# An audio tower in one kernel: attention on 64x64 TensorE tiles, merged weights, biases through gates, late norms on two rounded parts, pooled sums folded on GpSimd

**Trace summary.** One profiled execution on the slowest core, in us unless ns is written; L12 is line 12 of the kernel. 1 busy time (PEld: TensorE's weight loads), 2 busy tenths in 40 slices (PEclk: granted clock), 3 DMA queues, 4 the chain that ended last, 5 costly groups with the idle time before them and its releaser, 6 DMA issues.

```text
span 226.1 us, 4342 instructions
## 1 busy us (share of the span) xinstructions
PE 203.0 (90%) x1304; PEld 159.9 (71%) x1304; DVE 181.3 (80%) x392; ACT 118.2 (52%) x192; POOL 93.8 (41%) x91
## 2 busy tenths in 40 slices
PE   7898995867799998999989899896999999999891
PEld 4354643754699887888878798785877888777670
DVE  4356879989778979799688877866389999989995
ACT  2001133355566666665756746568867558655800
POOL 7503305565667502874114445243232535253520
PEclk9999998599999999999999999999999999999969
DMA  4999501111021211111111111320113122321000
GB/s 118 344 378 348 80 0 36 34 34 35 4 36 31 37 27 26 30 30 30 30 24 30 30 29 31 69 40 1 28 26 69 36 41 60 68 46 22 20 17 17
DMA packets 41212, 13.51 MB, mean 60 GB/s; under 512 B 36753, under 2 KB 40977, under 8 KB 41197
## 3 DMA queue, kind: packets, MB, share of 16 engines
q1 hardware_dynamic: 39213, 12.32, 22.9%
q0 software_dynamic: 448, 0.67, 0.9%
q10 hardware_dynamic: 1536, 0.33, 0.7%
HBM read 7.15 MB, written 0.77 MB: 35 GB/s over the span
## 4 chain that ended last, share of the span: by engine, by line
PE 57%; DVE 20%; ACT 7%; issue 7%; POOL 4%; DMA 2%; SPq 1%; DVEq 0%; ACTq 0%; POOLq 0%
PE bank L1039 14%; PE bank L939 7%; PE bank L856 5%; PE bank L951 4%; PE bank L906 4%; PE bank L1027 4%; PE bank L960 3%; DVE rmax L708 3%; POOL Pn L406 3%; PE bank L884 2%; DVE rsum L723 2%; DMA x_sb<-in_x_dram 2%; PE bank L1040 2%; PE bank L892 2%; PE bank L925 2%
## 5 line engine op out<-in xcount | busy, mean ns | idle before, releaser
L406 POOL TENSOR_TENSOR Pn<-Ex,rrec 128x752 f32<-128x752 f32 x16 | 23.3, 1459 | 44.2 <-DVE rrec L725 36.6
L400 POOL TENSOR_TENSOR prod<-x_sb,wbc 128x752 f32<-128x752 f32 (+1 forms) x16 | 25.3, 1585 | 36.7 <-ACT wbc L502 35.0
L906 PE MATMUL bank<-G,XT 128*128 128x188 f32 x128 | 26.7, 338 | 2.3 <-DVE XB L719 1.6
L827 DVE TENSOR_REDUCE ysel<-x_sb 128x64 f32<-128x512 f32 x24 | 25.4, 1058 | 0.8
L906 PEld LDWEIGHTS bank<-G,XT 128*128 128x128 f32 x128 | 21.7, 198 | 5.7 <-issue 2.2
L939 PE MATMUL bank<-PT,XB 128*128 128x188 f32 x128 | 24.6, 335 | 0.3
L519 ACT COPY G<-bank 128x376 f32<-128x376 f32 x32 | 14.3, 472 | 18.9 <-PE bank L892 18.9
L1039 PE MATMUL bank<-wd_coarse,h_coarse 128*128 128x512 f32 x48 | 23.2, 484 | 0.7 <-POOL h_fine L467 0.7
L467 POOL TENSOR_TENSOR h_fine<-Hs,h_coarse 128x752 fp32r<-128x752 f32 x8 | 14.3, 1784 | 22.5 <-ACT h_coarse L548 16.5
L856 PE MATMUL bank<-x_sb,wscore 128*96 128x376 f32 x64 | 21.5, 480 | 0.9 <-DMA x_sb<-in_x_dram 0.9
L939 PEld LDWEIGHTS bank<-PT,XB 128*128 128x128 f32 x128 | 20.0, 189 | 2.3 <-issue 0.5
(11 more groups left out here) (121 smaller groups left out, 455.0 us busy)
## 6 DMA issues: line engine op xcount, KB each, us to landing
x_sb<-in_x_dram SPq DMA_DIRECT2D x8, 750.0 KB, 11.2
XT<-xnT SPq DMA_DIRECT2D x64, 23.5 KB, 1.9
XG<-xn_coarse SPq DMA_DIRECT2D x32, 23.5 KB, 1.9
XG<-xn_fine SPq DMA_DIRECT2D x32, 23.5 KB, 1.9
xq<-xn_coarse SPq DMA_DIRECT2D x16, 47.0 KB, 2.1
xq<-xn_fine SPq DMA_DIRECT2D x16, 47.0 KB, 2.1
hq<-hT SPq DMA_DIRECT2D x16, 47.0 KB, 2.1
wd_sb<-in_L_ffn_Wd_dram SPq DMA_DIRECT2D x2, 256.0 KB, 7.4
```

The costliest lines, as they stand in the source:

```text
L400: pool.tensor_tensor(prod[:, s, direct:2, :], x_sb[:, at(n * 2 + direct, 2 - direct), :], wbc[:, s, direct:2, :], ALU.mult).then_inc(s_pro ...
L406: pool.tensor_tensor(Pn[s][:, :, 0:NW], Ex[:, :, :], rrec[s][:, :].unsqueeze(2).to_broadcast([P, 16, NW]), ALU.mult).then_inc(s_pn, 1)
L827: nc.vector.tensor_reduce(ysel[:, j, :], z[:, j % 2, :, :].rearrange("p e c -> p c e"), AX.X, ALU.add).then_inc(s_ys, 1)
L906: mm(psS[:, b // 2, (b % 2) * G4:(b % 2 + 1) * G4], XT[s][:, b, :], G[s][:, :, b * NW:(b + 1) * NW], start=True, stop=True)
```

**Timings so far.**

| what | value |
|---|---|
| median of 3 runs | 229.08 us (227.75 to 229.83) |
| profiled execution | 227.92 us, span 226.1 us |
| PE busy | 203.0 us (90%) in 1304 matmul instructions |
| PE weight loads busy | 159.9 us (71%) |
| DVE busy | 181.3 us (80%) |
| ACT busy | 118.2 us (52%) |
| POOL busy | 93.8 us (41%) |
| granted TensorE clock, mean | 0.977 |
| DMA | 13.51 MB in 41212 packets |
| chain that ended last | PE 57%, DVE 20%, ACT 7%, issue 7%, POOL 4%, DMA 2% |

**Computes.**

```python
# x: (64, 64, 375); windows of 8 samples, 47 windows; D = 64, 8 heads of rank 32, 256 hidden, 8 experts
xp = x.reshape(B, F, nw, k).transpose(0, 2, 3, 1)
weights = softmax(einsum('bwkf,of->bwko', xp, w) + b, axis=2)
h = sum(xp * weights, axis=2)                       # (64, 47, 64)

n = layernorm(h)
q = einsum('btd,hrd->bhtr', n, Q); k = einsum('bud,hrd->bhur', n, K)
attn = softmax(einsum('bhtr,bhur->bhtu', q, k) / sqrt(64), axis=-1)
h = h + einsum('bhtd,hde->bte', einsum('bhtu,bud->bhtd', attn, n), VO)

H = gelu(layernorm(h) @ W1 + b1)
probs = softmax(H @ Wg + bg); assign = argmax(probs)
out = h + probs[assign] * (H @ Wd[assign] + bd[assign])
```

**Change tried.**

- Scores, G, context and the hidden layer's products run on 64-row pieces of the array, G, scores and context on 64x64 quadrants that follow each other in different rows and columns; all of these in fp32, with one merged matrix for G instead of a coarse and a fine one. The tokens of a quarter stand in one tile with the two batches of a pair swapped beside them, made by one product, and nothing is reloaded by DMA per step.
- The window scores of pairs 0 to 7 and of 8 to 31 are two groups instead of four; the selection product takes them in fp32 without the three parts. Pairs 16 to 31 get their weights through a DRAM tensor that a DMA spreads over the partitions. For rounds 6 to 11 GpSimd adds the two halves of each window before VectorE sums.
- A matrix that centres replaces the subtraction of the mean. The second layer norm's products take a coarse and a fine fp32r part, made on GpSimd and ScalarE.
- The logits come transposed, two expert tiles at a time; the argmax and the gates work on both. The expert bias is a product of the transposed gates with a block-diagonal matrix of the biases, added to the residual in PSUM. The experts' outputs are interleaved so that the eight values of a sum are neighbours.
- The order of work is written out without loops. In the steps a context is made three steps after its scores, with four buffers of G and of the exponentials; before it was one step and two buffers.
- A few matmuls on a tile of zeros stand among the early ones, as four did at the start before.

The core of the diff, the new functions:

```diff
+    EARLY = 8
+    FOLDED = (6, 7, 8, 9, 10, 11)
+    GROUPS = [(0, 2), (8, 6)]
...
+        def place(n, j):
+            pair = 2 * n + j
+            g = 0 if pair < 8 else 1
+            i = pair - GROUPS[g][0]
+            return pair, g, i // 4, i % 4
...
+            def spread_by_dma(n):
+                i = n - EARLY
+                _, _, s, tile = place(n, 0)
+                if i == 0:
+                    sp.wait_ge(s_wrows, 64)
+                after(sp, s_prodp, n - NWB + 1 if i >= NWB else 0)
+                for b2 in range(2):
+                    sp.dma_start(wb[i % NWB][b2 * F:b2 * F + F, :, :],
+                                 wrows[s - 2, tile:tile + 2, b2, :].unsqueeze(0).to_broadcast([F, 2, T])).then_inc(s_wb[i % NWB], 16)
...
+            def product(n):
+                after(pool, s_pool, n - 3)
+                if n >= EARLY:
+                    i = n - EARLY
+                    pool.wait_ge(s_wb[i % NWB], 32 * (i // NWB + 1))
+                    pool.tensor_tensor(prod[:, n % 4, :, :], x_sb[:, 2 * n:2 * n + 2, :], wb[i % NWB][:, :, :], ALU.mult).then_inc(s_prodp, 1)
+                    return
                 pool.wait_ge(s_wcp, n + 1)
+                pool.tensor_tensor(prod[:, n % 4, 1, :], x_sb[:, place(n, 1)[0], :], wbc[:, n % 2, :], ALU.mult).then_inc(s_prodp, 1)
...
+            def fold(n):
+                if n < EARLY:
+                    pool.wait_ge(s_prod, n + 1)
+                pool.wait_ge(s_prodp, n + 1)
+                v = prod[:, n % 4].rearrange("p j (w k) -> p (j w) k", k=WIN)
+                pool.tensor_tensor(v[:, :, 0:WIN // 2], v[:, :, 0:WIN // 2], v[:, :, WIN // 2:WIN], ALU.add).then_inc(s_fold, 1)
...
+            def split_tokens(n):
+                q, m = n - NQ, n - NQ + 1
+                pool.wait_ge(s_res, (q + 1) * QS)
+                after(pool, s_mean, n if m > 1 else 0)
+                h = hT[:, q * QP:(q + 1) * QP, :].rearrange("p r t -> p (r t)")
+                pool.tensor_copy(tok_coarse[:, :], h).then_inc(s_tokc, 1)
+                pool.wait_ge(s_tokc, m)
+                pool.tensor_tensor(tok_fine[:, :], h, tok_coarse[:, :], ALU.subtract).then_inc(s_tokf, 1)
...
+            def direct(n):
+                dve.wait_ge(s_wbc, 2 * n + 1)
+                after(dve, s_pool, n - 3)
+                nc.vector.tensor_tensor(prod[:, n % 4, 0, :], x_sb[:, 2 * n, :], psW(n, 0), ALU.mult).then_inc(s_prod, 1)
...
+            def window_sum(n):
+                if n < EARLY:
                     dve.wait_ge(s_prod, n + 1)
                 dve.wait_ge(s_prodp, n + 1)
+                v = prod[:, n % 4].rearrange("p j (w k) -> p j w k", k=WIN)
+                if n in FOLDED:
+                    dve.wait_ge(s_fold, FOLDED.index(n) + 1)
+                    v = v[:, :, :, 0:WIN // 2]
+                nc.vector.tensor_reduce(hT[:, 2 * n:2 * n + 2, :], v, AX.X, ALU.add).then_inc(s_pool, 1)
...
+            def max_sub(k):
+                dve.wait_ge(s_s, k * 2 + 2)
+                sS = psS.rearrange("p h (g u) -> p h g u", u=NW)
+                link(dve, nc.vector.tensor_reduce(rmax[:, :].rearrange("p (h g) -> p h g", h=2), sS, AX.X, ALU.max), s_max, k + 1)
+                after(dve, s_t, 2 * (k - 3))
+                nc.vector.tensor_tensor(Ex[k % 4][:, :, :, :, 0:NW].rearrange("p h g c u -> p h (g c) u"), sS,
+                                        rmax[:, :].rearrange("p (h g) -> p h g", h=2).unsqueeze(3).to_broadcast([P, 2, 8, NW]),
+                                        ALU.subtract).then_inc(s_sub, 1)
...
+            def mix(t):
+                q, b2 = t // 2, t % 2
+                R = psR[q % 2].rearrange("p (j b c) -> p j b c", j=3, b=2)
+                after(dve, s_out[t % 2], STORES * (t // 2))
                 for j in range(3):
+                    dve.wait_ge(s_y, t * 3 + (j + 1))
+                    link(dve, nc.vector.tensor_tensor(z[:, j % 2, :, :], psY[j].rearrange("p (c e) -> p c e", e=E),
+                                                      gate[:, 2 * j + b2, :].unsqueeze(1).to_broadcast([P, F, E]), ALU.mult),
+                         s_z, t * 3 + (j + 1))
+                    nc.vector.tensor_reduce(ysel[:, j, :], z[:, j % 2, :, :], AX.X, ALU.add).then_inc(s_ys, 1)
+                    if t == NT - 1:
+                        dve.wait_ge(s_ys, t * 3 + (j + 1))
+                        dve.wait_ge(s_yb, q + 1)
+                        nc.vector.tensor_tensor(osb[t % 2][:, j, :], ysel[:, j, :], R[:, j, b2, :], ALU.add).then_inc(s_last, 1)
+                    if t == 0 and j == 0:
+                        residual(NSTEP - 1)
+                    if j == 1 and t in MEAN_IN:
+                        centred(MEAN_IN[t])
+                if t < NT - 1:
+                    dve.wait_ge(s_ys, t * 3 + 3)
+                    dve.wait_ge(s_yb, q + 1)
+                    nc.vector.tensor_tensor(osb[t % 2][:, :, :], ysel[:, :, :], R[:, :, b2, :], ALU.add).then_inc(s_fin, 1)
...
+            def spread_weights(n, j):
+                pair, g, s, tile = place(n, j)
+                lo = 32 * tile
+                mm(psW(n, j), sel[lo:lo + 32, s, :], wexp[lo:lo + 32, g, :], start=True, stop=True).then_inc(s_wbc, 1)
...
+            def flip_x(k):
+                q, r0 = k // QS, 2 * (k % QS)
+                if k % QS == 0:
+                    pe.wait_ge(s_xn, q + 1)
+                    pe.wait_ge(s_swap[q], 32)
+                after(pe, s_gev, 2 * k)
+                for r in range(2):
+                    nc.tensor.transpose(psG[:, r, GW:GX_COLS],
+                                        XQ[:, q, r0 + r, :, :].rearrange("p s t -> p (s t)"), ident[:, :])
...
+            def make_g(k):
+                q, r0 = k // QS, 2 * (k % QS)
+                for c2 in range(2):
+                    for a in range(2):
+                        c = 2 * a + c2
+                        for h2 in range(2):
+                            last = mm(psG[h2 * F:h2 * F + F, a, c2 * G4:(c2 + 1) * G4],
+                                      qk[a * F:a * F + F, c * P + h2 * F:c * P + h2 * F + F],
+                                      XQ[a * F:a * F + F, q, r0:r0 + 2, :, 0:NW].rearrange("p r s t -> p (r s) t"), start=True, stop=True)
+                        if c2 == 1:
+                            last.then_inc(s_g, 1)
...
+            def scores(k):
+                q, r0 = k // QS, 2 * (k % QS)
+                pe.wait_ge(s_gev, 2 * k + 2)
+                after(pe, s_sub, k)
+                for b2 in range(2):
+                    for h2, r in ((0, 0), (1, 1), (0, 1), (1, 0)):
+                        half = r ^ h2
+                        last = mm(psS[half * F:half * F + F, h2, b2 * G4:(b2 + 1) * G4],
+                                  XQ[h2 * F:h2 * F + F, q, r0 + r, b2 ^ h2, :],
+                                  g_cols(GX[k % 4], h2, b2, r), start=True, stop=True)
+                        if b2 == 1 and half == 1 - 0 * r and (h2, r) in ((0, 1), (1, 0)):
+                            last.then_inc(s_s, 1)
...
+            def context(k):
+                pe.wait_ge(s_pt, 2 * k + 2)
+                for b2 in range(2):
+                    for r in range(2):
+                        for cp, h2 in ((0, 0), (1, 1), (0, 1), (1, 0)):
+                            i = b2 * 2 + r
+                            x0 = r * GX_COLS + GW + (b2 ^ cp) * F
+                            last = mm(psC[h2 * F:h2 * F + F, cp, i * 2 * NW:(i + 1) * 2 * NW],
+                                      GX[k % 4][cp * F:cp * F + F, x0:x0 + F],
+                                      PT[k % 2][cp * F:cp * F + F, b2, h2, :, r ^ h2, :], start=True, stop=True)
                 last.then_inc(s_c, 1)
...
+            def block_of(t, j):
+                t0 = STARTS[j]
+                if j == 0:
+                    pe.wait_ge(s_hf, t + 1)
+                after(pe, s_z, t * 3 + (j - 2))
                 for c in range(HCH):
+                    for i, (h, w) in enumerate(((h_coarse, wd_coarse), (h_coarse, wd_fine), (h_fine, wd_coarse))):
+                        last = mm(psY[j], h[t % 2][:, c, t0:t0 + P], w[:, c, :], start=(c == 0 and i == 0), stop=(c == HCH - 1 and i == 2))
+                last.then_inc(s_y, 1)
...
+            def chosen_bias(q):
+                pe.wait_ge(s_gte, q + 1)
+                if q == 0:
+                    pe.wait_ge(s_bdload, 96)
+                mm(psR[q % 2], gateT[:, :], bdiag[:, :], start=False, stop=True).then_inc(s_yb, 1)
```

More of the change, by code:

```diff
@@ L242, in audio_tower_kernel @@
-        s_fin = sem("s_fin")
-        s_last = sem("s_last")
+        s_z, s_ys, s_fin, s_last = sem("s_z"), sem("s_ys"), sem("s_fin"), sem("s_last")
         s_out = [sem(f"s_out{i}") for i in range(2)]
         def after(eng, s, v):
-            if not isinstance(v, int) or v > 0:
+            if v > 0:
                 eng.wait_ge(s, v)
[L251 to L261, removed]
@@ new lines, in _ @@
+            for c in range(HCH):
+                coarse_weights(c)
```

(116 more changed lines are left out.)

1356 lines of the change are left out of this document (626 added, 730 removed).

**After the run.** The edit saved 21.5% of the run time.

The kernel takes 179.68 us, against 229.07 us before: a ratio of 0.785 with a 95% interval of 0.780 to 0.789. The profiled execution took 179.55 us with a span of 177.7 us.

A forecast was written before the change was run, and what follows sets the result against it. It took TensorE to bound the attention, and TensorE and VectorE both the experts. Attention steps 25 us, experts 9.6 us and head 16 us together take 51 us off 229.1 us: 178 us, range 166 to 193.

The forecast's parts named there:

- the head: Start to first residual: fewer softmax groups, no three-way weight split, no DMA reloads; first residual near 47 us, 16 us less.
- the attention steps: Attention stage: a step falls from 6.56 to 4.9 us, so 15 steps save 25 us.
- the old projections, 64 columns wide: Sign in the old profile that quadrants overlap: each projection lasts 250 ns, yet 256 of them take 14.0 us.
- G: Attention step: coarse half 1.05 us and fine half about as much; all of G expected at 0.9 us on quadrants.
- the scores: Attention step: 1.67 us expected to become 0.83 us as fp32 products on 64x64 quadrants, four at a time.
- the context: Attention step: expected to take about 0.7 us less on quadrants.
- the extra weight loads: Attention step: more, smaller weight loads stand against the gain; about 1 us was held back for them.
- The experts: Expert stage: a tile falls from 7.67 to 6.3 us, so 7 tiles save 9.6 us.
- shorter sums by VectorE: Expert stage: the strided reduction of 1.06 us takes about 0.7 us when contiguous, three per tile.
- The way to be not faster: Attention: quadrants in different rows or their loads wait for each other; half the serial cost gives 232 us; slower 0.03.

**Why the prediction was right in the whole, and where its terms were not.**

I predicted 178 us with a range of 166 to 193; 179.68 us was measured. That the total came within 2 us is luck: the head saved 9.3 us less than I had put down, and the attention steps 5.3 us and the stretch between attention and experts 3.4 us more. The direction isn't luck; the largest saving is where I expected it.

**Main cause.** The time fell because scores and context now run as fp32 products on four 64x64 quadrants of TensorE at once, in a stage that TensorE bounds. The matmuls of one attention step went from 5.84 to 4.02 us in uninterrupted stretches, and the step from 6.56 to 4.54 us; 15 steps gave 30.3 of the 48.4 us that the span lost. Scores and context are 1.50 us of a step's gain, some 22 us over 15 steps. With all those products put on one quadrant, the instructions and columns being the same, the kernel took 268.5 us, and the three groups took 2.57 to 2.69 us each instead of 0.64 to 0.80. The forecast took this overlap from the old projections, 64 columns wide, whose 256 instructions of 250 ns took only 14.0 us. The conclusion held, and for rows as well as columns, but the reading was weak: instructions on the full array overlap too (128 of the old scores, of 338 ns each, took 26.7 us and not 43). The old trace has a better one: on the chain of waits sixteen projection instructions of 94 columns took 0.80 us and eight of the context on the full array, with as many columns in all, 1.49 us. The Trainium skill, in "TensorEngine Tiling (Array Packing)", section "Key Properties", says that different tiles can load weights and multiply in parallel; the factors of 3.4 to 4.0 here agree. Whether it is the loads or the products whose overlap pays more wasn't separated.

**The attention step: right in kind, its parts mis-sized.** I put it at 4.9 us; it is 4.54. The part that I had mis-sized most was G, which I let fall from about 2.05 to 0.9 us. I had taken the busy times of the coarse and the fine half as their cost, and these overlap one another and their neighbours: on the chain of waits G's eight fp32r matmuls took 0.87 us, and sixteen fp32 instructions on quadrants take 0.80. Merging the two parts, quadrants included, was worth 0.07 us a step. Against that, the scores save 0.66 us where 0.84 was expected, the context 0.84 for 0.7, turning x 0.22 that wasn't in the sum, and the extra weight loads, for which I held about 1 us back, cost little. The other 0.2 us of a step's gain, 3 us in all, weren't isolated; TensorE stood idle 10.9 of 117 us in the attention before and 3.5 of 61 us after.

**The head: the step that failed.** I expected the first residual at 47 us, 16 us earlier; it came at 56.4, 6.7 us earlier. The work did start sooner: the first exponential of the attention runs at 36.9 us, for 47.3 before. But from the first exponential to the first residual it takes 19.5 us instead of 15.8. The new order puts the context three steps and the projection four steps behind the scores, and the chain between the two points also has three pairs of ScalarE's copies of G, 1.07 us a pair, and 1.46 us of matmuls on zeros. A deeper pipeline shows its first result later, and some of that may come back in the steps, where the 13th and 14th residual follow after 2.28 and 1.95 us; no run separates this.

The head also hangs on the granted clock, which I hadn't counted at all. With eleven of the sixteen early matmuls on zeros left out the kernel took 183.2 us, 3.6 us more: the clock between 31 and 39 us fell from 1.00 to 0.57, and the first residual moved from 56.4 to 60.3 us. But in that trace the clock was already low from about 10 us on, before the place of the first one left out. There is a trace of the new kernel with all its zeros in which only the layout of the expert outputs was changed, far behind the head: the clock was low early there too (0.54 from 8 to 16 us) and 1.00 from 22 us on, and the first residual came at 59.5 us. So 3.1 us of the head go with the early clock alone, the head's 6.7 us are a good case, and how much of the 3.6 us the zeros are worth isn't settled.

**The join: left out.** The join is the stretch between attention and experts. From the last residual to the first expert addition it is 4.7 us instead of 8.1. I had no term for it, and its 3.4 us make up for a third of what the head lacked. No run isolated it.

**The experts: size nearly right, reason half wrong.** I put a tile at 6.3 us, mostly on shorter sums by VectorE; over seven intervals it is 6.50 on average. But between 129 and 170 us TensorE is busy 40.79 of 40.80 us, and from 129 to 165.8 us it alone is on the chain. In the middle of the old stage it was so too, with 7.33 us per tile: 4.17 for the expert products, 0.69 for the biases, 1.57 for gates and turned tokens, 0.89 for the hidden layer. In the new one these come to 6.8 to 6.9 us: a bias product per two tiles instead of three per tile (0.33 us a tile) and gates and turned tokens worked in pairs (about 0.9 us), while the expert products of a tile take 4.48 us, and some 0.3 us of the late norms stand among the first tiles. That is 0.4 to 0.5 us a tile, 3 us or so of the 8.2 us that the seven intervals lost. Interleaving the experts in the old kernel alone, which shortened each sum from 1.06 to 0.69 us, saved 2.5 us of the same seven intervals (about 3 us of the whole, with an interval from 1.1 to 5.4 us), most of it at the ends of the stage. The last interval alone fell from 7.41 to 4.83 us, the largest single piece. In the new kernel VectorE's multiplications and sums are the chain from 165.8 us to the last addition; there my reason holds, as six of the shorter sums stand in it, 2.2 us by their difference. The parts of the expert stage other than the interleaving weren't run alone.

**The way to be not faster.** Half of a fully serial cost was priced at 232 us. The fully serial case is real: with everything on one quadrant the kernel took 89 us more, but the order of the kernel avoids it. Even with each quadrant's products in a row the kernel took 198.0 us.

The additions of pooled window halves on GpSimd shortened six sums on VectorE from 0.92 to 0.52 us, 2.4 us in all. They weren't tested alone, nor were the rounded parts of the late norms.

**What to carry to other kernels.**

Where contraction and output are 64 wide, order fp32 matmuls so that neighbours sit in different quadrants, and count what the instructions take one after the other on one quadrant, over four; here this turned 2.6 us into 0.65. Price a group by its piece of the chain of waits in an uninterrupted stretch, not by its busy time, which overlaps its neighbours. When the pipeline is made deeper, measure the head by when work starts, not by its first result, and compare the granted clock of two traces, stretch by stretch, before you compare their heads: here it alone moved the first residual by 3.1 us.

**What the runs showed of the hardware that I had not expected.**

- Order within a group is partly forgiven. Runs of four instructions in one quadrant cost G 0.02 us (0.80 to 0.82) and the scores some 0.2 us (0.64 to about 0.88); runs of eight made the context over twice as long (0.65 to nearly 1.6 us).
- A strided side costs VectorE as much on the write as on the read: 128x512 fp32 took 0.69 us with both sides contiguous, 1.06 us for the sum with a strided read, and 1.06 to 1.13 us for the multiplication with a strided write of 32 or 256 bytes. The Trainium skill, in "SBUF — State Buffer", section "Door 1: The DMA port swizzle", says that accesses which leave a 16-byte line each time pay a penalty; the three times agree.
- The six instructions of a block of expert products, all on the full array, take 1.38 to 1.40 us on the chain, but 1.59 us in the kernel after where they follow the hidden layer's 64-row or the logits' 32-column products. (In the kernel before, where the hidden layer used the full array, they take 1.38 to 1.41 us, apart from a block of 1.52 and one of 1.58 us that each began just as GpSimd's fine part was done.) The sixteen score instructions take 0.64 us behind the context's 64x64 products and 0.80 us, at 43.89 us, behind a product on the full array, as G does behind the turning of x. The Trainium skill, in "TensorEngine Tiling (Array Packing)", section "Key Properties", says that a change of tiling mode drains TensorE; these rows agree, with 0.16 to 0.2 us for each change. No run took a change of mode away alone.
- The granted clock of the head differs between executions of the same early work: from 8 to 16 us it was 1.00 in one trace and 0.54 in another, and the first residual came 3.1 us later. It fell a second time, to 0.57 between 31 and 39 us, only where the zeros were left out, after nine us in which TensorE was busy 5.71 us; in the kernel after it was busy 7.85 of these nine and kept 1.00.
